# A graph-attention kernel: the second list's sorting levels placed inside the first list's edge batches

### What does this kernel compute?

```python
h = (x_flat @ W_gat).reshape(M, HEADS, NUM_EXPERTS)          # M = 16384 tokens, 4 heads
src = concatenate([edge_index[0], arange(M)]); dst = concatenate([edge_index[1], arange(M)])
e = leaky_relu((h * att_src).sum(-1)[src] + (h * att_dst).sum(-1)[dst], 0.2)
e_max = segment_max(e, dst, M)
ee = exp(e - e_max[dst])
denom = segment_sum(ee, dst, M)
agg = segment_sum(h[src] * (ee / (denom[dst] + 1e-16))[:, :, None], dst, M) + b_gat
scores = layernorm(agg, ln_gamma, ln_beta).reshape(M, HEADS, NUM_EXPERTS).mean(1)
topk_s, topk_i = top_k(scores, 2);  w = softmax(topk_s)
for ei in range(4):
    g = where(topk_i == ei, w, 0).sum(-1)
    out += g[..., None] * (gelu(x @ W1[ei] + b1[ei]) @ W2[ei] + b2[ei])
```

### Which lines change?

REST's rows and its seven levels move into batches 0 to 7, in five pieces a batch. The expert slots become half as large (four tiles, 65 in all): 22 ahead of the levels, two in each of batches 0 to 7, up to four in each of batches 8 to 14. TensorE turns a one-hot block inside the batch that uses it, through one PSUM bank; VectorE makes the next one after the present batch's `tops`. REST's counting comes after batch 7, the trips after batch 9, the counting and merging of far edges after batch 11. A token's own state and the split `dests` are set up during REST's sort in rows. GpSimd loads ten batches before it waits for REST's list. Token transposes ahead of the node products take two tiles at once.

```diff
-    ROWS_OF = (0, 1, 2, 3, 4, 5, 6, 0, 1, 2, 5, 6, 0, 1, 2, 5)
+    ROWS_OF = (0, 1, 2, 3, 4, 5, 6, 0, 1, 2, 0, 1, 2, 0, 1, 2)
-    REST_AFTER = 6
-    GE = 8
+    GE = 4
+    LEVEL_BATCHES = 8
+    CUTS_AFTER = 9
...
+        SLOTS_AT = [0, 22]
+        for b in range(N_MAIN):
+            SLOTS_AT.append(min(EXPERTS, SLOTS_AT[-1] + (2 if b < LEVEL_BATCHES else 4)))
...
 # GpSimd
-                if b == 5:
-                    pool.wait_ge(S["expert_ready"], NE * NG)
-            for b in range(REST_AFTER):
+            for b in range(CUTS_AFTER + 1):
                 load_rows(b)
             pool.wait_ge(S["list_out"], 32)
             cut_words_of(2)
+            load_rows(CUTS_AFTER + 1)
+            extra_keys(0)
+            for b in range(CUTS_AFTER + 2, EXTRA_AFTER):
+                load_rows(b)
             pool.wait_ge(S["passes_ready"], 1)
...
 # ScalarE, in batch
+                if levels and b >= 1:
+                    move_up(REST, LOG_W + b)
+                turn_hot(ph, b, n)
                 act.wait_ge(ph.sem("fade_go"), n + 1)
...
                 copy(wgt_b[:, 0:ph.cols, 0:SUMS], wgt[:, 0:ph.cols]).then_inc(ph.sem("wgt_hi"), 1)
+                if levels and b >= 1:
+                    move_down(REST, LOG_W + b)
                 act.wait_ge(ph.sem("mid_go"), n + 1)
                 copy(wgt_b[:, 0:ph.cols, SUMS:2 * SUMS], wgt_rest[:, 0:ph.cols]).then_inc(ph.sem("wgt_mid"), 1)
+                if ph is MAIN:
+                    for j in experts_at(b):
+                        expert_slot(j)
                 if not last:
-                    turn_hot(ph, b + 1, n + 1)
+                    pack(ph, b + 1)
+                if levels and b + 1 < LEVEL_BATCHES:
+                    turned(REST, LOG_W + b + 1)
...
 # TensorE, nodes_slot
-                    for i in range(GB):
-                        ins = t.transpose(pt[0][0:F, 512 + i * P:512 + (i + 1) * P], xn[:, m * GB + i, :], ident[:])
+                    for i in range(GB // 2):
+                        two = slice(m * GB + 2 * i, m * GB + 2 * i + 2)
+                        ins = t.transpose(pt[0][:, 512 + i * P:512 + (i + 1) * P],
+                                          xn[:, two, :].rearrange("p t f -> p (t f)"), ident[:])
...
 # TensorE, turn_hot: one bank of PSUM
-                    if b > 0 or j >= 2:
-                        hold(pe, ph.lead + "hot_t_ready", n * groups + j - 1)
+                    if b > 0 or j >= 1:
+                        hold(pe, ph.lead + "hot_t_ready", n * groups + j)
...
 # TensorE, in batch
+                if levels:
+                    move_up(REST, LOG_W + b)
                 hold(pe, ph.lead + "top_done", n + 1)
...
+                turn_hot(ph, b, n)
                 hold(pe, ph.lead + "tops_ready", n + 1)
...
+                if levels:
+                    move_down(REST, LOG_W + b)
+                if ph is MAIN:
+                    for j in experts_at(b):
+                        expert_slot(j)
                 hold(pe, ph.lead + "wgt_ready", n + 1)
...
-                if not last:
-                    turn_hot(ph, b + 1, n + 1)
...
 # VectorE
+            def rest_beside(ph, b, place):
+                if ph is not MAIN or b >= LEVEL_BATCHES:
+                    return
+                k = LOG_W + b
+                if b == 0:
+                    ... (the rows of the list, two steps at a place)
+                else:
+                    if place == "top":
+                        level_up(REST, k, 0, (b + 2) // 2)
+                    elif place == "most":
+                        level_up(REST, k, (b + 2) // 2)
+                        level_across(REST, k)
+                    elif place == "given":
+                        level_columns(REST, k)
+                    elif place == "mid":
+                        level_down(REST, k, 0, 4)
+                    elif place == "sums":
+                        level_down(REST, k, 4)
...
 # VectorE, in batch: make_hot(ph, b + 1) goes from the start to the place "most"
-                if not last:
-                    make_hot(ph, b + 1)
+                rest_beside(ph, b, "top")
                 dve.wait_ge(ph.sem("top_turned"), n + 1)
...
+                rest_beside(ph, b, "most")
+                if not last:
+                    make_hot(ph, b + 1)
                 dve.wait_ge(ph.sem("most_done"), n + 1)
...
             for b in range(EXTRA_AFTER):
                 batch(c1, MAIN, b, b, b == EXTRA_AFTER - 1)
+                if b == LEVEL_BATCHES - 1:
+                    count_rest()
+                if b == CUTS_AFTER:
+                    count_trips()
+                if b == CUTS_AFTER + 1:
+                    decode_extra(c1, 0)
+            count_far()
+            merge_far()
```

More of the change, by code:

```diff
@@ L237, in audio_tower @@
                 x_rows[:, 0:MC], x_rows[:, MC:2 * MC],
[L238 to L243, removed]
+                carve(arena, 48 * NE * F, MC, ROW)[0], carve(arena, 48 * NE * F + MC * ROW, MC, ROW)[0]]
+        hot = [turned_x[:, M // 2 + i * MC * P // 2:M // 2 + (i + 1) * MC * P // 2].bitcast(BF16)
+               .rearrange("p (c n) -> p c n", n=P) for i in range(2)]
+        hot_t_early = arena[:, 56 * NE * F:].bitcast(BF16).rearrange("p (c n) -> p c n", n=P)
+        hot_t_late = turned_x[:, 0:MC * P // 2].bitcast(BF16).rearrange("p (c n) -> p c n", n=P)
         fence = sb("fence", [P, STEP])
@@ L288, in audio_tower @@
         ones_col = sb("ones_col", [P, 1], BF16)
[L289 to L300, removed]
+        window, _ = carve(sort[0][:, HALF:W], 0, WINDOW * STEP)
+        win_diff, _ = carve(sort[1][:, HALF:W], 0, WINDOW * STEP)
+        win_key = window.bitcast(I32)
+        win_node = window[:, 0:WINDOW * STEP // 2].bitcast(BF16)
+        less = [ap.bitcast(BF16) for ap in (window[:, WINDOW * STEP // 2:], win_diff[:, 0:WINDOW * STEP // 2])]
         pt = [ctx.enter_context(nc.psum_tensor(f"pt{i}", [P, 1024], F32)) for i in range(4)]
@@ L429, in audio_tower, with experts_at, expert_tiles, hot_t_of @@
         EXPERTS = NE * NG + 1
[L430 to L436, removed]
+        SLOTS_AT = [0, 22]
+        for b in range(N_MAIN):
+            SLOTS_AT.append(min(EXPERTS, SLOTS_AT[-1] + (2 if b < LEVEL_BATCHES else 4)))
+        def experts_at(b):
+            return range(SLOTS_AT[b + 1], SLOTS_AT[b + 2])
+        def expert_tiles(n):
+            first = 2 * GE * (n // 2) + n % 2
+            return slice(first, first + 2 * GE - 1, 2)
+        def hot_t_of(ph, b):
+            return hot_t_early if ph is MAIN and b < ARENA_HOT else hot_t_late
+        MISC, MOST, SUMS_AT = pt[1][:, 512:1024], pt[2][:, 0:512], pt[2][:, 512:1024]
+        lanes_row = pt[2][:, 896:1024]
+        N_WEIGHTS = 22 + 3 * NE
         def quarter(q):
@@ L879, in batch @@
                     .then_inc(ph.sem("logits_packed"), 1)
-                turned = pt[1][0:ph.lanes, 128:128 + STEP // 2].bitcast(BF16)
+            def batch(ph, b, n, last):
+                levels = ph is MAIN and b < LEVEL_BATCHES
+                turned_l = MISC[0:ph.lanes, 128:128 + STEP // 2].bitcast(BF16)
                 act.wait_ge(ph.sem("logits_turned"), n + 1)
-                copy(fence[0:ph.lanes], turned, scale=BIG, bias=-BIG).then_inc(ph.sem("fence_done"), 1)
-                copy(is_end[0:ph.lanes, 0:STEP - 1], turned[:, 1:], scale=-1.0, bias=1.0)\
+                copy(fence[0:ph.lanes], turned_l, scale=BIG, bias=-BIG).then_inc(ph.sem("fence_done"), 1)
+                copy(is_end[0:ph.lanes, 0:STEP - 1], turned_l[:, 1:], scale=-1.0, bias=1.0)\
                     .then_inc(ph.sem("fence_done"), 1)
+                if levels and b >= 1:
+                    move_up(REST, LOG_W + b)
+                turn_hot(ph, b, n)
                 act.wait_ge(ph.sem("fade_go"), n + 1)
@@ L1023, in nodes_slot @@
                         pe.wait_ge(S["ext_ready"], m - 1)
-                    for i in range(GB):
-                        tile = (m - 1) * GB + i
-                        ins = t.matmul(pt[1][:, 512 + i * EXT:512 + (i + 1) * EXT], xn2_t[:, tile * P:(tile + 1) * P],
-                                       w_ext[:], start=True, stop=True)
+                    for i in range(GB // 2):
+                        two = (m - 1) * GB // 2 + i
+                        ins = t.matmul(pt[1][:, 512 + 2 * i * EXT:512 + 2 * (i + 1) * EXT],
+                                       xn2_t[:, two * P:(two + 1) * P], w_ext[:].rearrange("p a b -> p (a b)"),
+                                       start=True, stop=True)
                     ins.then_inc(S["ext_done"], 1)
@@ L1060, in expert_slot @@
                 if j < NE * NG:
-                    g, e = divmod(j, NE)
-                    for i in range(2):
-                        first = g * GE * P + i * 512
-                        ins = t.matmul(pt[2][:, i * 512:(i + 1) * 512], w1_s[:, e, :], xn2_t[:, first:first + 512],
-                                       start=True, stop=True)
```

(150 more changed lines are left out.)

383 lines of the change are left out of this document (162 added, 221 removed).

### What did one profiled run look like?

How to read it: one execution, slowest core, us unless ns; L and a number is a source line. 1 busy time by engine, 2 the same in 40 slices (tenths; PEclk the granted TensorE clock), 3 DMA queues, 4 the chain that set the end, 5 groups by cost and what they waited for, 6 DMA issues and landing times.

```text
span 1505.7 us, 13563 instructions
## 1 busy us (share of the span) xinstructions
PE 695.0 (46%) x4354; PEld 519.3 (34%) x4354; DVE 1091.1 (72%) x2518; ACT 390.4 (26%) x756; POOL 735.3 (49%) x709
## 2 busy tenths in 40 slices
PE   2424465489954896999884000332333311211221
PEld 1324355367743463565553000232322211211111
DVE  7999989897899833666576199666666534687776
ACT  0123333544322221222221000322323311233322
POOL 1665535500000577777003770377777777777400
PEclk9666666555555555555555555555555555555555
DMA  3010110000000101001000100010101010111100
GB/s 114 28 42 28 42 36 36 0 1 1 5 5 19 17 9 8 9 8 9 2 0 18 18 9 1 4 9 9 9 9 10 9 8 9 9 22 15 13 15 14
DMA packets 48057, 23.63 MB, mean 16 GB/s; under 512 B 28931, under 2 KB 46605, under 8 KB 47732
## 3 DMA queue, kind: packets, MB, share of 16 engines
q0 software_dynamic: 18912, 6.76, 5.0%
q1 hardware_dynamic: 20820, 15.37, 3.4%
q10 hardware_dynamic: 8256, 0.66, 0.4%
HBM read 17.61 MB, written 5.12 MB: 15 GB/s over the span
## 4 chain that ended last, share of the span: by engine, by line
DVE 38%; PE 25%; POOL 17%; issue 13%; ACT 5%; DMA 2%; POOLq 0%; DVEq 0%; SPq 0%; ACTq 0%
DVE sort L1280 10%; DVE sort L1279 9%; PE pt L1075 6%; PE pt L1064 6%; POOL hidden L647 6%; POOL sort L647 4%; POOL x_rows L693 4%; POOL rows L647 2%; DVE arena L1386 1%; ACT turned_x L705 1%; DVE arena L1385 1%; PE pt L1041 1%; PE pt L1050 1%; DVE turned_x L1748 1%; ACT xn L705 1%
## 5 line engine op out<-in xcount | busy, mean ns | idle before, releaser
L1279 DVE TENSOR_TENSOR sort<-sort 128x256 f32<-128x256 f32 (+1 forms) x522 | 274.2, 525 | 56.9 <-ACT sort L705 52.4
L1280 DVE TENSOR_TENSOR sort<-sort 128x256 f32<-128x256 f32 (+1 forms) x522 | 271.7, 520 | 0.0
L647 POOL DMA_INDIRECT sort<-table,src_main x192 | 187.0, 974 | 119.2 <-issue 57.9
L647 POOL DMA_INDIRECT hidden<-table,src_main x160 | 154.9, 968 | 143.4 <-ACT arena L705 95.0
L1064 PE MATMUL pt<-turned_x,w_s 64*128 64x512 f32 x128 | 120.9, 1098 | 0.0
L1075 PE MATMUL pt<-w_s,hidden 128*128 128x64 f32 x512 | 117.6, 425 | 0.0
L1075 PEld LDWEIGHTS pt<-w_s,hidden 128*128 128x128 f32 x512 | 111.6, 331 | 13.9 <-issue 13.9
L647 POOL DMA_INDIRECT rows<-table,src_main x96 | 96.3, 1003 | 29.3 <-issue 29.3
L705 ACT ACTIVATE turned_x<-pt 128x1024 bf16<-128x1024 bf16 (+1 forms) x88 | 78.6, 944 | 113.7 <-PE pt L1161 93.8
L963 PE MATMUL pt<-tok_w,arena 128*128 128x128 f32 x256 | 59.2, 425 | 86.4 <-ACT arena L705 86.4
L598 POOL TENSOR_TENSOR arena<-arena 128x512 f32<-128x512 f32 x16 | 27.0, 1688 | 136.5 <-ACT arena L726 136.5
(11 more groups left out here) (363 smaller groups left out, 1577.9 us busy)
## 6 DMA issues: line engine op xcount, KB each, us to landing
arena<-in_x SPq DMA_DIRECT2D x16, 512.0 KB, 4.0
sort<-table,src_main POOLq DMA_INDIRECT x192, 2.4
hidden<-table,src_main POOLq DMA_INDIRECT x160, 2.4
sort<-in_L_ffn_edge_index SPq DMA_DIRECT2D x2, 1024.0 KB, 6.0
rows<-table,src_main POOLq DMA_INDIRECT x96, 2.4
out<-h SPq DMA_DIRECT2D x3, 512.0 KB, 4.1
flat<-turned_x SPq DMA_DIRECT2D x1, 1280.0 KB
flat<-sort SPq DMA_DIRECT2D x2, 512.0 KB, 3.1
```

The lines of the kernel that those rows point to most:

```text
L647: g.indirect_dma_start(rows[buf][:, c, :], None, table, bass.IndirectOffsetOnAxis(ap=src_main[:, at:at + 1], axis=0))\
L1279: v.tensor_tensor(lesser, lo, hi, ALU.min).then_inc(S["sorted_ops"], 1)
L1280: v.tensor_tensor(greater, lo, hi, ALU.max).then_inc(S["sorted_ops"], 1)
```

### What were the times without the change?

| what | value |
|---|---|
| median of 3 runs | 1506.66 us (1500.08 to 1507.9) |
| the profiled execution's own time | 1507.47 us |
| its span | 1505.7 us |
| VectorE busy | 1091.1 us (72%) |
| GpSimd busy | 735.3 us (49%) |
| TensorE busy, matmul / weight load | 695.0 us (46%) / 519.3 us (34%) |
| ScalarE busy | 390.4 us (26%) |
| chain that ended last | VectorE 38%, TensorE 25%, GpSimd 17%, issue 13%, ScalarE 5% |

### Faster or slower?

New time over old: 0.954, so faster.

| | before | after |
|---|---|---|
| median of four runs on the same chips | 1503.37 us (1491.19 to 1507.9) | 1433.54 us (1430.55 to 1434.5) |
| span of the profiled execution | 1505.7 us | 1432.6 us |

The ratio of after to before is 0.954, with a 95% interval of 0.948 to 0.961. The kernel became 4.6% faster.

The account below looks back on a forecast made before the run. It took VectorE's waits for TensorE's transposes between expert products, and in the batches, as the limit; -154 us removed and +119 added gave -35 us, so 1472 us, between 1428 and 1520.

Parts of the forecast that it names:

- Joined rounds: Eight batches and REST's levels, 419 us apart, fill each other's waits: 336 us together, a gain of 83.
- Waits that vanish: Gone: VectorE's stop for the gathers (about 30 us), idle time before the extra rows (25), state now built earlier (8).
- the paired transposes: Paired node transposes shorten TensorE's part of the first list, ahead of the levels, by perhaps 8 us.
- the gathers' limit: GpSimd's gathers stay at one in 1.25 us and only just keep up at the extra rows.
- Late expert slots: 27 half-size slots in batches 8 to 14, between given and sums products, cost about 12 us a batch, 85 in all.
- The one-hot transposes now stand before the product that needs them and use one bank instead of two: Turning the block there costs some 3 us in each of eight batches and in the extra ones, 34 in all.

### Why was the prediction right in its direction and half its size?

The prediction was 1472 us, 35 us faster; measured were 1433.5 us, 70 us faster. Its main reason held; one of its costs was paid back by a gain that it left out.

**The main cause.** VectorE's sorting levels waited for TensorE and ScalarE, and so did the batches; put inside one another they fill each other's waits. The same levels and eight batches took 398 us before (219.2 + 178.9), of which VectorE waited for 137, and 314 us joined, of which it waited for 55. With the levels put back ahead of the batches and all else left as changed, the kernel took 1519.5 us: 86 us more than the changed kernel, and 1.0% more than the kernel before. Without the joining the change is a small loss.

The spans of the two profiled executions, cut at corresponding events, differ as follows; each number is a difference of starts on VectorE, or a sum of such differences (the wait of batch 11 for its rows, 5.6 us after the change, stands in the third line):

| stretch | before, us | after, us | difference | predicted |
|---|---|---|---|---|
| up to REST's rows | 589.9 | 578.8 | -11.1 | -8 |
| rows, levels, batches 0 to 7 | 398.1 | 314.3 | -83.8 | -83 |
| counting, far edges and their waits | 171.4 | 102.4 | -69.0 | -63 |
| batches 8 to 11 | 93.0 | 145.9 | +52.9 | |
| extra batches | 62.5 | 62.7 | +0.2 | |
| batches 12 to 15, merges, end | 190.8 | 228.5 | +37.7 | |
| the last three together | | | +90.8 | +119 |
| sum | | | -73.1 | -35 |

- **Joined rounds, "336 us, a gain of 83".** Right in its difference, but not in its parts, so that the agreement of 83 with 83.8 is in part luck. Both of its totals stood some 21 us too high: 419 us apart (measured 398) and 336 joined (measured 314). It put VectorE's work at about 300 us and its waits at 36; measured are 259 of work and 55 of waits. Its own shares do not give the 300 either: 60% of eight batches and half of the levels are about 230. It foresaw rounds (a batch with one level of the sort inside it) of 42 us each; rounds 0 to 3 take 31 to 35 us, and rounds 4 to 7 take 46, because they run at the pace of GpSimd's gathers and wait 34.8 us for rows. The prediction placed the gathers' limit only at the extra rows.
- **Waits that vanish, "about 30, 25 and 8", and the paired transposes, "perhaps 8".** Right in size: 69 us measured against 63, and 11 us against 8 ahead of the levels. That these pieces caused it is read from the two traces; no run takes one of them back alone. A wait of 40.06 us stays ahead of the first joined round (48.87 before the change), as the list there is turned on ScalarE behind the last of 22 expert slots, one in 4.2 us:

```profile
578.78 0.42 DVE L1836 TENSOR_TENSOR_SCAN top<-fence,pt 128x128 f32<-128x128 f32 x1 [40.06 <-ACT is_end L714]
```

- **Late expert slots, "85 in all".** Right. The wait for the sums grew from 1.72 to 15.35 us in six batches and to 9.73 in one, 89.8 us together; with the slots moved out of batch 9 it was 1.72 us there again. This is the largest cost of the change. Moving 23 of the late slots into the joined rounds gave back only 13.6 us (1420.0 us), as each slot beyond two lengthened a round by 3.7 us of work or used up its slack.
- **"The one-hot transposes now stand before the product that needs them and use one bank instead of two: some 3 us in each of eight batches and in the extra ones, 34."** This is the step that failed. It priced the turn (TensorE's transposes of the block inside the batch) and left out what the same edit gives back: making the next block, 4.42 us of VectorE, left the open and went under that turn. Of the 90.8 us that the late stretches grew, 89.8 are the expert slots; about one is left for everything else. With the block made at the start of the batch again the kernel took 1458.3 us, 24.7 us more, and a batch 4.1 us longer: about so much the turn through one bank would have cost, of the 34 us predicted, without the new place of the block. With two banks again it took 1404.0 us, 29.5 us less; of the 33.9 us by which the span became shorter, 22.4 lie in the stretches that use the second bank (2.6 us in each of six batches, 3.5 and 4.0 in two others, less longer waits for rows) and 11.5 ahead of them, where the gathers ran faster. A batch without slots takes 23.2 us before and after the change. The cost and the gain of the edit cancel.

33 of the 38 us between the predicted and the measured difference of the spans are this one term.

### What carries over to other kernels?

When two serial chains of one engine wait on the same helpers, interleaving their steps is worth at most the waits of both, and less where a third engine sets the pace; here two stretches of 219 and 179 us with 137 us of waits became one of 314 with 55, of which 34.8 are waits for gathered rows. Work that is moved off one chain (the expert slots) is gained only where the chain that takes it has room: with the levels put back ahead of the batches, but without experts, they took 50 us less, batches 0 to 7 about 50 more with 16 of the half slots in them, and the slots in the later batches cost another 90. When an edit moves one piece into a wait and another piece out of it, price both, or the sum comes out one-sided.

### What did the runs show of the hardware?

A gather on GpSimd takes 0.94 us in most cases. In the changed kernel one gather in each of rounds 1 to 7 takes 3.94 us. Here it is in round 4, with the last of a run of compares on VectorE and the reduce that follows:

```profile
750.88 1.10 POOL L654 DMA_INDIRECT arena<-table,src_main  x1 [0.30 <-issue]
752.28 3.94 POOL L654 DMA_INDIRECT arena<-table,src_main  x1 [0.30 <-issue]
755.78 0.42 DVE L1303 TENSOR_TENSOR sort<-sort 128x256 f32<-128x256 f32 x1
756.12 0.40 DVE L1919 TENSOR_REDUCE xn<-pt 128x80 f32<-128x240 f32 x1
756.53 0.95 POOL L654 DMA_INDIRECT arena<-table,src_main  x1 [0.30 <-issue]
```

Every one of them ended 0.02 to 0.03 us after the last of a run of compares whose operands both lie in SBUF, and 0.10 to 0.12 us after that reduce began. With the late slots moved into the rounds there are four. They too end with the run, though VectorE then stands idle and no reduce follows for some 6 us or more:

```profile
644.97 3.95 POOL L654 DMA_INDIRECT x_rows<-table,src_main  x1 [0.30 <-issue]
648.47 0.42 DVE L1303 TENSOR_TENSOR sort<-sort 128x256 f32<-128x256 f32 x1
```

So it is the end of the run that goes with the end of the gather. In the batches and levels of the kernel before and of the one with the levels first there is none. With the next one-hot block made at the start of the batch there are seven again; with two PSUM banks for the one-hot transposes there are three, and rounds 4 and 5 without one run 41.6 us apart instead of 44.3. So 11.5 us of that kernel's gain depend on the moment at which a gather meets the compares. Why some meet them and are not held is open.

The Trainium skill, SBUF — State Buffer, in the section on who interferes with whom, says that a VectorE instruction with two inputs in SBUF contends with a GpSimd instruction that reads SBUF. The place where the long gathers end agrees with it; that most gathers beside the same compares take 0.94 to 1.1 us is not explained by it.
